# Two whole score tiles in four PSUM banks, one exp per tile, and a ring of three banks for all other products

### Which function is being tuned?

```python
qh = (q @ Wq.T + bq).reshape(bs, -1, H, DK).transpose(0, 2, 1, 3)
kh = (k @ Wk.T + bk).reshape(bs, -1, H, DK).transpose(0, 2, 1, 3)
vh = (v @ Wv.T + bv).reshape(bs, -1, H, DK).transpose(0, 2, 1, 3)
scores = jnp.einsum('bhqd,bhkd->bhqk', qh, kh) / math.sqrt(DK)   # 32 x 16 x 56 x 1500
attn = jax.nn.softmax(scores, axis=-1)
out = jnp.einsum('bhqk,bhkd->bhqd', attn, vh)
x = _layernorm(x + out.transpose(0, 2, 1, 3).reshape(bs, -1, D) @ Wo.T + bo)
```

### What does the change do?

Each score tile now takes banks 0 and 1 or banks 2 and 3, in turn, and one ScalarE instruction takes the exp of both halves (125 x 896). TensorE may write tile t once the exp of tile t-2 is done; before, it waited for the exp of the first half of tile t-1. The ring has three banks (4 to 6). The plan keeps the units of steps 0 to 2 together and those of steps 3 to 5, but deals them differently to the groups.

```diff
-RING = 4
-RING_AT = 3
+RING = 3
+RING_AT = 4
...
-END_SLOT = 3
+END_SLOT = 2
...
-U1_SHIFT = 3
+U1_SHIFT = 1
...
-M_ORDER = ((3, 0), (0, 0), (4, 0), (1, 0), (5, 0), (2, 0), (6, 0), (0, 1), (4, 1), (3, 1), (1, 1), (5, 1),
+M_ORDER = ((3, 0), (0, 0), (4, 0), (1, 0), (5, 0), (2, 0), (6, 0), (3, 1), (0, 1), (4, 1), (1, 1), (5, 1),
            (2, 1), (6, 1), (0, 2), (4, 2), (3, 2), (1, 2), (5, 2), (2, 2), (6, 2))
-PAIRS = (1, 3, 5, 7, 10, 12, 14, 17, 19)
+PAIRS = (1, 3, 5, 8, 10, 12, 14, 17, 19)
 SHARED = MB // 2
-PLAN = ((("M1", "M1", "M1", "K2"), ("M1", "M1"), ()),
+PLAN = ((("M1", "K2"), ("M1", "M1"), ("M1", "M1")),
         (("M1", "M1", "V"), ("M1", "M1"), ("T",)),
-        (("M1", "K2", "M1", "M1"), (), ("M1", "M1")),
+        (("M1", "K2"), ("M1", "M1"), ("M1", "M1")),
         (("K2", "Z"), (), ("X",)),
         (("M2", "V"), ("M2", "M2"), ("Y",)),
-        (("M2", "M2", "V", "M2", "M2"), (), ()))
+        (("V",), ("M2", "M2"), ("M2", "M2")))
...
                 def exp(b, t):
-                    for half in range(2):
-                        k = 2 * t + half
-                        act.wait_ge(s_ready, b * 2 * KT + k + 1)
-                        if half == 0:
-                            wait_past(act, pv_done, b * KT + t - PBUF + 1)
-                        nc.scalar.activation(probs[0:KP, t % PBUF, half * 2 * GC:(half + 1) * 2 * GC],
-                                             scores[k % RING_AT][0:KP, 0:2 * GC], ACT.Exp, scale=SCALE).then_inc(p_ready, 1)
+                    act.wait_ge(s_ready, b * 2 * KT + 2 * t + 2)
+                    wait_past(act, pv_done, b * KT + t - PBUF + 1)
+                    at = 2 * (t % 2)
+                    nc.scalar.activation(probs[0:KP, t % PBUF, :].rearrange("p (h n) -> p h n", h=2),
+                                         psum[0:KP, at:at + 2, 0:2 * GC], ACT.Exp, scale=SCALE).then_inc(p_ready, 1)
...
-                    wait_past(pe, p_ready, b * 2 * KT + 2 * t - 1)
+                    wait_past(pe, p_ready, b * KT + t - 1)
                     for g in range(G):
                         for half in range(2):
                             rows = slice(HALF * half, HALF * half + HALF)
-                            mm = nc.tensor.matmul(scores[(2 * t + half) % RING_AT][:, g * PAIR:(g + 1) * PAIR],
+                            mm = nc.tensor.matmul(scores[2 * (t % 2) + half][:, g * PAIR:(g + 1) * PAIR],
...
-                    pe.wait_ge(p_ready, b * 2 * KT + 2 * t + 2)
+                    pe.wait_ge(p_ready, b * KT + t + 1)
```

More of the change, by code:

```diff
@@ L1137, in _ @@
                 body(B - 1, last, 1, False, False, True, held_by(B - 2, last, 0, False, True, True))
-                pe.wait_ge(p_ready, B * 2 * KT)
+                pe.wait_ge(p_ready, B * KT)
                 for k in range(UNITS + PROJECT_LAG):
```

### What did one profiled run look like?

The page is one execution under the profiler, slowest core; times in us unless marked ns, Lnnn a source line. Parts: engine busy times, 40 slices in busy tenths (PEclk is TensorE's granted clock), DMA queues, the critical chain, the costliest instruction groups (busy, mean ns, idle before and its releaser), DMA issues.

```text
span 760.2 us, 33311 instructions
## 1 busy us (share of the span) xinstructions
PE 684.2 (90%) x12468; PEld 444.3 (58%) x12468; DVE 582.5 (77%) x1139; ACT 549.5 (72%) x1123; POOL 469.3 (62%) x507
## 2 busy tenths in 40 slices
PE   6778876899799999999999999999999999988883
PEld 3556542465466666666666666666666666656553
DVE  4768857677588888888888878888888888883597
ACT  4436633687688888888888888888888888876751
POOL 6512183466657677777766677767777766622464
PEclk9889976899999999999999999999999999998997
DMA  7201133668658777777787777778777778750001
GB/s 214 82 3 41 41 96 49 118 144 175 139 128 157 142 153 158 172 164 142 155 152 150 152 152 150 142 146 163 158 176 146 154 147 154 132 102 3 3 0 49
DMA packets 39404, 93.18 MB, mean 123 GB/s; under 512 B 7880, under 2 KB 14536, under 8 KB 39368
## 3 DMA queue, kind: packets, MB, share of 16 engines
q1 hardware_dynamic: 39368, 92.69, 60.3%
HBM read 66.06 MB, written 26.54 MB: 122 GB/s over the span
## 4 chain that ended last, share of the span: by engine, by line
PE 68%; DVE 13%; issue 9%; ACT 8%; POOL 1%; DMA 1%; ACTq 0%; DVEq 0%; POOLq 0%
PE psum L972 14%; PE psum L999 12%; PE psum L1016 11%; PE psum L960 9%; PE psum L1022 8%; DVE mx L1270 4%; ACT probs L729 4%; PE psum L952 4%; PE psum L887 1%; PE psum L872 1%; PE psum L980 1%; PE psum L858 1%; DVE k_stack L1408 1%; ACT k L749 1%; DVE rden L1205 1%
## 5 line engine op out<-in xcount | busy, mean ns | idle before, releaser
L1270 DVE TENSOR_REDUCE mx<-psum 128x1 f32<-128x500 f32 x672 | 421.8, 673 | 107.5 <-PE psum L972 104.3
L729 ACT ACTIVATE probs<-psum 125x448 f32<-125x448 f32 x768 | 376.2, 544 | 89.8 <-PE psum L999 86.4
L972 PE MATMUL psum<-kh,q_max 64*128 64x500 f16 (+1 forms) x672 | 149.3, 386 | 11.0 <-DVE mx L1270 9.3
L999 PE MATMUL psum<-q_diag,k_stack 64*128 64x112 f16 x3072 | 143.2, 212 | 12.5 <-issue 5.2
L1016 PE MATMUL psum<-probs,v_ext 125*32 125x112 f32 x3072 | 150.4, 267 | 3.4 <-issue 3.4
L1022 PE MATMUL psum<-probs,v_ext 125*32 125x112 f32 x3072 | 146.0, 262 | 0.0
L999 PEld LDWEIGHTS psum<-q_diag,k_stack 64*128 64x128 f16 x3072 | 90.5, 95 | 83.4 <-ACT probs L729 47.7
L560 POOL CAST kh<-k 128x500 f16<-128x500 f32 x96 | 57.7, 601 | 126.3 <-ACT k L749 123.9
L548 POOL TENSOR_TENSOR c_hl<-c_in,c_hl 128x500 f16<-128x500 f32 x96 | 109.9, 1145 | 7.7
L566 POOL TENSOR_TENSOR kl<-k,kh 128x500 f16<-128x500 f32 x96 | 106.5, 1136 | 0.2
L1016 PEld LDWEIGHTS psum<-probs,v_ext 125*32 125x32 f32 x3072 | 74.6, 110 | 34.1 <-issue 25.2
(11 more groups left out here) (143 smaller groups left out, 690.8 us busy)
## 6 DMA issues: line engine op xcount, KB each, us to landing
k_stack<-k_halves SPq DMA_DIRECT2D x192, 187.5 KB, 6.2
c_in<-ctx_in SPq DMA_DIRECT2D x32, 750.0 KB, 5.4
k_halves<-kh SPq DMA_DIRECT2D x32, 375.0 KB, 5.8
k_halves<-kl SPq DMA_DIRECT2D x32, 375.0 KB, 6.3
q_stack<-q_halves SPq DMA_DIRECT2D x32, 64.0 KB, 2.3
q_diag<-mT SPq DMA_DIRECT2D x64, 0.8 KB
q_diag<-mT SPq DMA_DIRECT2D x64, 0.1 KB
out<-x_all SPq DMA_DIRECT2D x8, 112.0 KB
```

The costliest lines, as they stand in the source:

```text
L729: nc.scalar.activation(probs[0:KP, t % PBUF, half * 2 * GC:(half + 1) * 2 * GC], scores[k % RING_AT][0:KP, 0:2 * GC], ACT.Exp, scale=SCALE ...
L972: last = nc.tensor.matmul(bank[:, 0:CH], q_max[u][rows, r * P:(r + 1) * P], kh[u][rows, c * CH:(c + 1) * CH], start=True, stop=True)
L999: mm = nc.tensor.matmul(scores[(2 * t + half) % RING_AT][:, g * PAIR:(g + 1) * PAIR], k_stack[u][rows, g, t * KP:t * KP + P], q_diag[u][ro ...
L1270: dve.tensor_reduce(mx[:, r * KC + c:r * KC + c + 1], bank[:, 0:CH], AX.X, ALU.max).then_inc(mx_done, 1)
```

### How fast was the old version?

| | before |
|---|---|
| measured, median of 3 (lowest to highest) | 761.7 us (757.19 to 765.27) |
| the profiled execution, its own time | 761.97 us |
| its span in the profile | 760.2 us |
| TensorE matmul busy | 684.2 us, 90% |
| VectorE busy | 582.5 us, 77% |
| ScalarE busy | 549.5 us, 72% |
| GpSimd busy | 469.3 us, 62% |
| mean granted TensorE clock | 0.952 |

### What happened to the run time?

The kernel now needs 7.0% more time.

The changed kernel took 807.1 us (median of 10 runs, 805.45 to 811.5), the kernel before 759.59 us (10 runs, 748.15 to 765.27): slower by 47.5 us. The ratio is 1.0697, 95% interval 1.0647 to 1.0747. Ratios are of fast runs alone, which leaves out the five slowest of the kernel before and puts this ratio above that of the two medians, 1.063. The forecast was 785 us, slower, with 752 to 810 as its range.

The account below looks back on a forecast made before the run. TensorE sets the loop's pace, with VectorE nearly full in steps 0 to 2. Ring cost +1.0 less score gain 0.2 gives +0.8 us a batch, +25 us over 31 batches: 787 us; predicted 785 us, range 752 to 810.

Parts of the forecast that it names:

- VectorE nearly full in steps 0 to 2: Steps 0 to 2 of a batch: 14 maxima at 0.62 us each fill 8.6 of 8.93 us of VectorE's time.
- VectorE running dry for one handoff: Steps 0 to 2, ring of three: 0.12 plus 0.41 us each, about three times, 1.6 us a batch.
- The sum for steps 0 to 2: Ring waits in steps 0 to 2: 1.6 us less some 0.6 us that one such wait costs now, net +1.0.
- VectorE would enter step 0 with maxima of step 5 still to do: Moving the last M2 pair directly ahead of the next M1 starts step 0 with VectorE behind; no size given.
- The gain from whole score tiles: At the score tiles, waiting for tile t-2 saves 0.2 us a batch of the 1.5 us of waits for ScalarE.
- One exp instead of two saves little: At the score tiles: one exp saves ScalarE little by itself, as 544 ns for 448 columns is nearly all streaming.
- From a batch to the total: Over the loop: +0.8 us a batch times 31 batches gives +25 us.

### Why the forecast had the right direction and half the size

**Main cause: the ring lost a bank.** With three ring banks instead of four and nothing else changed but the numbering of slots, the kernel took 815.9 us against 758.9 us, 57 us more. That is more than the 47.5 us of the whole change (807.1 against 759.6 us). TensorE fills a bank, VectorE or ScalarE empties it, and with three banks TensorE comes back to a bank before it is empty. From 300 to 600 us the weight loads of the units for the maxima waited 28.5 us for VectorE in the changed kernel, instead of 11.4, and their matmuls 17.2 us instead of 2.9 (in part the same time, so the two are not added).

**VectorE nearly full in steps 0 to 2, and so on the path: right, shown.** With each maximum over half the columns, the changed kernel took 763.7 and the kernel before 740.0 us. The gap shrank from 47.5 to 23.6 us.

**VectorE running dry for one handoff where a unit that ScalarE empties (K2 or V) holds a bank: right, and the price of one was right.** The forecast had 0.53 us, about three times in steps 0 to 2. The trace after shows idle times of 0.55, 0.64 and 0.55 us, and a fourth of 0.28. When the first maximum of a pair no longer waited for the bank of the second, the four fell from 2.02 to 1.53 us together, and the kernel from 807.1 to 797.8 us.

**The sum for steps 0 to 2: the step that failed.** The forecast added +1.0 us a batch: 1.6 us for the three times in which VectorE runs dry, less 0.6 us for one such wait in the kernel before. That VectorE would enter step 0 with maxima of step 5 still to do, it named but gave no price. The trace shows +1.96 us (8.93 to 10.89) in one kind of round and +1.72 us (9.61 to 11.33) in the other. For the first kind, VectorE's rows give the sum in the forecast's own terms, counted from the score tile that opens step 0:

- In the kernel before, VectorE took up the first maximum of step 0 0.62 us after that score tile (408.34 to 408.96). After the change this took some 1.27 us (424.78 to about 426.05), as four older maxima of about 0.60 us each came first, from 423.65 on: +0.65 us. This is the term that stood at nothing.
- From there on VectorE was idle for 2.02 us (0.55 + 0.64 + 0.28 + 0.55) instead of 0.70 us (0.28 + 0.27 + 0.15): +1.32 us, where the forecast had 1.6 - 0.6 = 1.0.

Together +1.97 us. TensorE's starts say the same from the other side. Its work that lies further apart than the same neighbours do without a wait gives about 0.4 us ahead of K2, 0.2 ahead of the next pair of maxima, 1.0 at the largest wait, 0.2 ahead of V and 0.4 ahead of the pair after it: 2.2 us, less one wait of about 0.3 us in the trace before (0.54 us from the score tile to the maxima at 410.35, where 0.21 is usual), so 1.9 us. At the largest wait, from the score tile at 428.30 to the maxima at 429.55, VectorE is never idle: it finishes a pair, copies the output of the batch before (0.38 us) and reduces one maximum of the next pair, and only then the second bank is free. TensorE waits for all that VectorE still has queued, and not only while VectorE runs dry.

These terms are a count in one batch and not a test of each. With four ring banks the new order alone took 779.2 us, 20 us more than before, or 0.65 us for each of 31 batches; but with three banks it made no difference that can be measured (816.8 against 815.9 us). So the late start is no fixed charge that adds to that of the missing bank.

**The gain from whole score tiles: -0.2 us a batch was forecast, and some 0.1 us is what the traces show.** Steps 3 to 5 took 8.19 before and 8.30 us after in one kind of round, 8.43 and 8.41 us in the other. The idle time for ScalarE at the score weights fell from 25.4 to 13.2 us in 300 us, but all idle time ahead of these loads stayed, 38.9 and 39.5 us. Set beside the same ring and plan with the old scores, two rounds take 38.93 instead of 39.15 us, 0.1 us a batch or 3 us in all. The medians differ by 9.7 us (816.8 and 807.1 us), with ratios whose intervals overlap; where the rest comes from is not shown.

**One exp instead of two saves little: right, for another reason than the forecast's.** It held that the 544 ns of an exp over 448 columns are nearly all streaming. They are not: 448 columns more made it 919 ns, 375 ns more, so 169 of the 544 ns do not grow with the columns. The saving is small all the same, 0.92 instead of 0.98 us a tile, because the two halves overlapped: twice 544 ns fitted into 0.98 us. The Trainium skill, "VectorE: DVE Perf Modes", section "The TRN2 errata", gives ScalarE a fixed 172 cycles per instruction from PSUM at 1.2 GHz. An estimate from that page would be 143 ns saved per tile. That is near the 169 ns of the records taken singly; of the saving the trace shows 60 ns, and the measurement decides.

**What stays open.** Some 24 us remain between the kernels when maxima are short (763.7 and 740.0 us). They too lie in steps 0 to 2, which take 9.40 against 8.55 us in one kind of round, and waits for VectorE are part of them: from 300 to 600 us the weight loads for the maxima waited 18.0 us for it in the changed kernel and 7.4 us in the kernel before, their matmuls 6.8 us and nothing. A part of that is the fixed length of the trip to VectorE and back (two pairs one score tile apart start 0.99 us apart even then); how it divides between that, the order and the banks that ScalarE empties was not separated.

**From a batch to the total.** The neighbouring rounds of the traces differ by 1.9 us a batch (two rounds took 17.12 + 18.04 us before and 19.19 + 19.74 us after). From the first to the last transpose of the maxima, 31 rounds, the loop took 560.3 us before and 610.0 us after: 1.60 us a batch. The steady rounds alone would give 58 us; the first four rounds, about 82 and 83 us together, and the last, 21.1 and 20.4 us, lost next to nothing.

### What carries over to other kernels?

Before a buffer is taken from a shared ring, walk one period of the plan with the starts and ends of the trace, for both engines, and note for each reuse when the emptying engine is done with everything queued ahead. Here the idle times of the emptying engine, three handoffs less what was there before, were priced at 1.0 of the 1.96 us; that this engine starts behind was left out. Two fills with little between them and a bank in common cost a whole trip to the other engine and back, and an engine that is 80% busy over the loop can be nearly full in half of it. A shorter wait for one engine in a list of waits is no gain by itself: look at all idle time ahead of the same instructions.

### What did the runs show of the hardware?

A score tile's exp of 448 + 448 columns took 0.98 us as two instructions and 0.92 us as one over two banks, so merging two back-to-back instructions saved 60 ns, although their single records, 544 ns for 448 columns and 919 ns for 896, have 169 ns that do not grow with the columns. A bank's trip from TensorE to VectorE and back had about 0.6 us beside the reduction itself: 0.99 us between the starts of two pairs, with reductions of 413 ns. A reduction from PSUM took 1.04 ns more for each element more (413 ns for 250, 674 ns for 500).
